# A gated recurrent block with routed experts: the sixth block of tokens moved ahead of the experts, and the last block's finish rearranged

### What does this kernel compute?

```python
xn = _layernorm(x)
# branch s
h = _rmsnorm(xn, ln1_w)
x_in = h @ w_in.T
gate = sigmoid(h @ w_gate.T)
a = sigmoid(a_param + x_in @ w_a.T)
y = gate * _hawk_scan(x_in, a)        # new = a*state + sqrt(1 - a*a + 1e-8)*x_in, over time
r = xn + y @ w_out.T
h2 = _rmsnorm(r, ln2_w)
s = r + silu(h2 @ w_mlp_gate.T) * (h2 @ w_mlp_up.T) @ w_mlp_down.T
# branch g: 8 experts of inner width 352, the best 2 for each token, and a shared one of 176
top_v, top_i = top_k(xn @ gate_w, 2)
combine = softmax(top_v) placed at top_i
d[e] = silu(xn @ Wg[e]) * (xn @ Wu[e]) @ Wd[e]
shared = silu(xn @ Sg) * (xn @ Su) @ Sd
g = silu(sum_e combine[e] * d[e] + shared)
return x + s * g
```

### What does the change do?

Six blocks instead of five run ahead of the experts. The first five keep their loop form on ScalarE and VectorE, and block 5 is written out behind it. Block 6 then comes directly after the experts, and block 7 last.

The whole input is loaded back into `x_back` by one DMA, and VectorE adds it for every block (`add_x`), where a GpSimd DMA did for seven of the eight.

Block 7's two rows per token from `moved` are summed into a buffer of their own, `last_results`, laid over `wd_sb`. VectorE adds them to the shared expert's result straight from PSUM (`last_shared`), ScalarE takes the SiLU, VectorE multiplies it by `s_tok` and adds the input; when the MLP's result is there, it is multiplied by the same SiLU and added, in two halves, each half stored by a DMA of its own. The last block's shared down projection moves from ahead of the MLP's up projection into it, and the SiLUs, gates and additions of blocks 0 to 6 lie inside blocks 6 and 7 in a new order. Declarations of semaphores are left out here.

```diff
     QT = NT // 4
-    FRONT = 5
+    FRONT = 6
...
         passed = carve(room, routing, [P, TILES, E])
-        x_back = room[:, 0 : BLK].rearrange("p (t d) -> p t d", d=P)
+        x_back = room[:, 0 : NT * P].rearrange("p (t d) -> p t d", d=P)
+        last_results = wd_sb[:, :, :].rearrange("p e i -> p (e i)")[:, 0:BLK].rearrange("p (t d) -> p t d", d=P)
...
             sp.wait_ge(experts_known, 1)
-            sp.dma_start(x_back[:, :, :], xt[:, NT - BT :, :]).then_inc(x_again, 16)
+            sp.dma_start(x_back[:, :, :], xt[:, :, :]).then_inc(x_again, 16)
...
-            for f in range(NB):
-                if f < NB - 1:
-                    sp.wait_ge(gated[f], 16)
-                else:
-                    sp.wait_ge(last_gated_done, 1)
-                sp.dma_start(ot[:, f * BT : (f + 1) * BT, :], shared[:, f * BT : (f + 1) * BT, :]).then_inc(out_stored, 16)
-            sp.wait_ge(out_stored, 16 * NB)
+            def store(t0, t1):
+                sp.dma_start(ot[:, t0:t1, :], shared[:, t0:t1, :]).then_inc(out_stored, 16)
...
+            for f in range(NB - 1):
+                sp.wait_ge(final_done, f + 1)
+                store(f * BT, (f + 1) * BT)
+            for h in range(2):
+                sp.wait_ge(final_done, NB + h)
+                store((NB - 1) * BT + h * BT // 2, (NB - 1) * BT + (h + 1) * BT // 2)
+            sp.wait_ge(out_stored, 16 * (NB + 1))
...
-            def add_x(f):
-                pool.wait_ge(product_done, f + 1)
-                pool.dma_start(shared[:, f * BT : (f + 1) * BT, :], xt[:, f * BT : (f + 1) * BT, :],
-                               accum_op=ALU.add).then_inc(gated[f], 16)
...
                 add_results(f, 1)
-            for c in range(2):
-                add_results(FRONT, c)
-            for f in range(2):
-                add_x(f)
+            pool.dma_start(
+                last_results[:, :, :], moved[(NB - 1) * BLK : NB * BLK, :].rearrange("(t p) d -> p t d", p=P)
+            ).then_inc(last_loaded, 16)
...
                 add_results(NB - 2, c)
-            for f in range(2, 5):
-                add_x(f)
-            for c in range(2):
-                add_results(NB - 1, c)
-            for f in range(5, NB - 1):
-                add_x(f)
+            pool.wait_ge(last_loaded, 16)
+            pool.dma_start(
+                last_results[:, :, :], moved[TOK + (NB - 1) * BLK : TOK + NB * BLK, :].rearrange("(t p) d -> p t d", p=P),
+                accum_op=ALU.add,
+            ).then_inc(last_loaded, 16)
...
-            def mlp_up(b, ahead, shared_end):
+            def mlp_up(b, ahead):
...
                     if j == 2:
-                        if shared_end:
-                            shared_down(b)
+                        shared_down(b)
...
                 if alone:
-                    pe.wait_ge(shared_done, b + 1)
+                    pe.wait_ge(last_step, 1)
...
                     turn_h2(b)
-                if not ahead:
-                    shared_down(b)
-                mlp_up(b, ahead, shared_end=ahead)
+                mlp_up(b, ahead)
...
             pe.wait_ge(e_out_done, TILES + 3)
-            run_block(FRONT, projected=1)
-            for b in range(FRONT + 1, NB - 2):
-                run_block(b)
-            run_block(NB - 2, ahead=1)
+            run_block(NB - 2, ahead=1, projected=1)
...
-            def run_block(b, ahead=2, first=0, finals=(), split=0):
+            def run_block(b, ahead=2, first=0, split=0):
...
                             rec_gate(q)
-                for f in finals:
-                    silu_final(f)
                 if not ahead:
-                    take_shared(b)
-                    silu_final(NB - 3)
-                    silu_final(NB - 2)
+                    for f in range(2, 4):
+                        silu_final(f)
...
                         up_weight_hi(b, n - (SC + 2))
+                    if ahead == 1 and n == SC + IC - 1:
+                        silu_final(0)
...
                             take_shared(b)
+                        else:
+                            for f in range(4, NB - 1):
+                                silu_final(f)
...
             run_block(0, first=1)
-            with act.Fori(1, FRONT) as b:
+            with act.Fori(1, 1 + E // 2) as b:
                 run_block(b, split=1)
+            for b in range(1 + E // 2, FRONT):
+                run_block(b)
...
-            run_block(FRONT)
-            silu_final(0)
+            run_block(NB - 2, ahead=1)
             silu_final(1)
-            run_block(NB - 2, ahead=1, finals=[2])
-            silu_final(3)
-            silu_final(4)
             run_block(NB - 1, ahead=0)
-            silu_final(NB - 1)
+            act.wait_ge(last_step, 1)
+            act.activation(shared[:, NT - BT :, :], shared[:, NT - BT :, :], ACT.Silu).then_inc(silu_f_done, 1)
...
-            def run_block(b, ahead=2, before=1, early_gates=(), late_gates=(), state_free=None, split=0):
+            def add_x(f):
+                rows = slice(f * BT, (f + 1) * BT)
+                dve.wait_ge(product_done, f + 1)
+                dve.wait_ge(x_again, 16)
+                dve.tensor_tensor(shared[:, rows, :], shared[:, rows, :], x_back[:, rows, :], ALU.add).then_inc(
+                    final_done, 1
+                )
...
+            def run_block(b, ahead=2, before=1, state_free=None, split=0):
...
                 middle(b)
-                for f in early_gates:
-                    gate(f)
+                if not ahead:
+                    gate(1)
+                    add_x(1)
...
                 make_h2(b)
+                if not ahead:
+                    make_s(b - 1)
...
                 shared_act(b, 1)
-                if before:
+                if before and ahead:
...
                     make_h(b + 2)
-                for f in late_gates:
-                    gate(f)
+                if not ahead:
+                    gate(2)
+                    add_x(2)
...
                     make_y(b + 1)
+                if not ahead:
+                    gate(3)
                 mlp_product(b, 1)
+                if not ahead:
+                    add_x(3)
+                    last_shared()
+                    gate(4)
+                    add_x(4)
...
                         up_weight_lo(b, j - 2)
+                    if not ahead and j == IC - 1:
+                        gate(5)
...
             dve.wait_ge(zeroed, 16 * -(-TILES // BLANKS))
-            with dve.Fori(1, FRONT) as b:
+            with dve.Fori(1, 1 + E // 2) as b:
                 run_block(b, split=1)
+            dve.wait_ge(up_lo_done, E)
+            for b in range(1 + E // 2, FRONT):
+                run_block(b)
...
+            def last_shared():
+                dve.wait_ge(sh_out_done, NB)
+                dve.wait_ge(last_loaded, 32)
+                dve.tensor_tensor(shared[:, NT - BT :, :], bytok[:, :].rearrange("p (t d) -> p t d", d=P),
+                                  last_results[:, :, :], ALU.add).then_inc(last_step, 1)
...
-            run_block(FRONT, state_free=tiles_stored)
-            run_block(NB - 2, ahead=1, early_gates=[0], late_gates=[1, 2])
-            run_block(NB - 1, ahead=0, early_gates=[3, 4], late_gates=[5])
+            run_block(NB - 2, ahead=1, state_free=tiles_stored)
+            gate(0)
+            add_x(0)
+            run_block(NB - 1, ahead=0)
+            add_x(5)
             gate(NB - 2)
-            make_s(NB - 1)
-            gate(NB - 1)
-            dve.wait_ge(product_done, NB)
-            dve.wait_ge(x_again, 16)
-            dve.tensor_tensor(shared[:, NT - BT :, :], shared[:, NT - BT :, :], x_back[:, :, :], ALU.add).then_inc(
-                last_gated_done, 1
-            )
+            add_x(NB - 2)
...
+            last = slice(NT - BT, NT)
+            dve.wait_ge(silu_f_done, NB)
+            dve.tensor_tensor(s_tok[:, last, :], s_tok[:, last, :], shared[:, last, :], ALU.mult).then_inc(last_step, 1)
+            dve.wait_ge(last_step, 2)
+            dve.tensor_tensor(s_tok[:, last, :], s_tok[:, last, :], x_back[:, last, :], ALU.add).then_inc(last_step, 1)
+            dve.wait_ge(mlp_out_done, NB)
+            for h in range(2):
+                part = slice(NT - BT + h * BT // 2, NT - BT + (h + 1) * BT // 2)
+                mlp = bytok[:, h * BLK // 2 : (h + 1) * BLK // 2].rearrange("p (t d) -> p t d", d=P)
+                dve.tensor_tensor(shared[:, part, :], mlp, shared[:, part, :], ALU.mult).then_inc(last_step, 1)
+                dve.wait_ge(last_step, 4 + h)
+                dve.tensor_tensor(shared[:, part, :], shared[:, part, :], s_tok[:, part, :], ALU.add).then_inc(
+                    final_done, 1
+                )
```

More of the change, by code:

```diff
@@ L287, in gated_recurrent_moe_kernel @@
         product_done = sem("product_done")
-        last_gated_done = sem("last_gated_done")
         up_hi_done = sem("up_hi_done")
@@ L353, in gated_recurrent_moe_kernel @@
```

(4 more changed lines are left out.)

### What did one profiled run look like?

The page is one execution under the profiler, slowest core; times in us unless marked ns, Lnnn a source line. Parts: engine busy times, 40 slices in busy tenths (PEclk is TensorE's granted clock), DMA queues, the critical chain, the costliest instruction groups (busy, mean ns, idle before and its releaser), DMA issues.

```text
span 396.4 us, 7598 instructions
## 1 busy us (share of the span) xinstructions
PE 347.9 (88%) x2246; PEld 316.1 (80%) x2247; DVE 248.5 (63%) x596; ACT 225.6 (57%) x487; POOL 187.1 (47%) x184
## 2 busy tenths in 40 slices
PE   2895759999899998299999999999999998997792
PEld 2784548878788886299999999999999987877682
DVE  5958789696978969045545545555555459587323
ACT  2899363757668594055555555555555465784540
POOL 6000007787887878224444444444444459213331
PEclk9878797999999999589999999999999999999978
DMA  8999500114131331302212221222222029955938
GB/s 229 302 241 213 99 0 16 48 42 120 47 113 42 82 104 47 74 22 68 69 54 66 68 64 56 67 67 55 65 67 67 34 36 156 115 79 83 173 46 154
DMA packets 53780, 35.16 MB, mean 89 GB/s; under 512 B 5600, under 2 KB 51472, under 8 KB 53760
## 3 DMA queue, kind: packets, MB, share of 16 engines
q1 hardware_dynamic: 36480, 19.44, 21.0%
q0 software_dynamic: 16464, 14.95, 18.6%
q10 hardware_dynamic: 816, 0.52, 0.4%
HBM read 19.16 MB, written 15.74 MB: 88 GB/s over the span
## 4 chain that ended last, share of the span: by engine, by line
PE 49%; POOL 20%; DVE 11%; ACT 9%; issue 7%; DMA 2%; ACTq 0%; DVEq 0%; SPq 0%
POOL slots L472 20%; PE pair L795 12%; PE pair L778 6%; PE pair L786 6%; PE pair L780 6%; PE pair L779 6%; PE turned L760 2%; PE bytok L639 2%; PE bytok L677 2%; DVE state L1192 2%; ACT xn L874 2%; DMA rec_room<-in_L_attn_w_a_dram 1%; PE pair L539 1%; PE pair L541 1%; PE pair L540 1%
## 5 line engine op out<-in xcount | busy, mean ns | idle before, releaser
L472 POOL DMA_INDIRECT slots<-xn,slot_i x64 | 79.9, 1248 | 73.0 <-DVE slot_i L1346 53.9
L495 POOL DMA_INDIRECT moved<-state,room x71 | 68.3, 961 | 91.2 <-DVE state L1538 91.2
L1530 DVE TENSOR_TENSOR act_e<-rec_room,pair 128x352 f32<-128x352 f32 x71 | 37.0, 521 | 46.4 <-ACT rec_room L1044 46.4
L795 PE MATMUL pair<-wd_sb,rec_room 128*128 x426 | 59.1, 275 | 0.7 <-ACT rec_room L1048 0.7
L795 PEld LDWEIGHTS pair<-wd_sb,rec_room 128*128 128x128 f32 x426 | 56.4, 191 | 0.9 <-issue 0.9
L1048 ACT ACTIVATE rec_room<-pair 128x384 f32<-128x384 f32 x71 | 34.9, 492 | 37.6 <-PE pair L786 37.5
L778 PE MATMUL pair<-up_hi,part_hi 128*128 x142 | 52.7, 371 | 0.0
L1044 ACT ACTIVATE rec_room<-pair 128x352 f32<-128x352 f32 x71 | 33.0, 465 | 33.1 <-PE pair L780 31.9
L780 PE MATMUL pair<-up_hi,part_lo 128*128 x142 | 46.5, 328 | 0.0
L779 PE MATMUL pair<-up_lo,part_hi 128*128 x142 | 46.2, 325 | 0.0
L956 ACT ACTIVATE act_room<-pair 128x512 f32<-128x512 f32 (+1 forms) x48 | 28.7, 598 | 29.7 <-PE pair L541 28.7
(11 more groups left out here) (167 smaller groups left out, 745.7 us busy)
## 6 DMA issues: line engine op xcount, KB each, us to landing
room<-slots SPq DMA_DIRECT2D x71, 65.0 KB, 1.8
slots<-results SPq DMA_DIRECT2D x10, 455.0 KB, 9.6
results<-moved POOLq DMA_DIRECT2D x16, 256.0 KB, 6.7
room<-in_L_attn_x_dram SPq DMA_DIRECT2D x9, 256.0 KB, 4.5
out_dram<-results SPq DMA_DIRECT2D x8, 256.0 KB, 2.9
results<-in_L_attn_x_dram POOLq DMA_DIRECT2D x7, 256.0 KB, 5.8
results<-in_L_ffn_Wg_dram SPq DMA_DIRECT2D x8, 176.0 KB, 2.7
results<-in_L_ffn_Wu_dram SPq DMA_DIRECT2D x8, 176.0 KB, 3.1
```

The lines of the kernel that those rows point to most:

```text
L472: pool.indirect_dma_start(slots, bass.IndirectOffsetOnAxis(ap=slot_i[:, c, t : t + 1], axis=0), xn[:, t, 0:ROW], None).then_inc(scattered[ ...
L495: pool.indirect_dma_start(moved, bass.IndirectOffsetOnAxis(ap=x_tile[:, t % RING, P : P + 1].bitcast(I32), axis=0), y_tile[:, t % 4, :], N ...
L795: last = pe.matmul(pair[2][:, 1, 0:P], actT[:, j % 2, c * P : (c + 1) * P], wd_flat[:, bass.ds(e * (EC * P) + c * P, P)], start=(c == 0), ...
L1530: dve.tensor_tensor(act_e[:, j % 2, 0:I], silu_e[:, j % 2, :], pair[j % 2][:, 1, 0:I], ALU.mult).then_inc(e_act_done, 1)
```

### How long did it take before?

| | |
|---|---|
| time, median of 3 runs | 398.62 us (398.3 to 398.9) |
| time of the profiled execution | 398.18 us |
| its span | 396.4 us |
| mean granted clock of TensorE | 0.948 |
| TensorE (PE) busy | 347.9 us, 88% |
| VectorE (DVE) busy | 248.5 us, 63% |
| ScalarE (ACT) busy | 225.6 us, 57% |
| GpSimd (POOL) busy | 187.1 us, 47% |
| chain that ended last | PE 49%, POOL 20%, DVE 11%, ACT 9%, issue 7%, DMA 2% |
| scatter into `slots`, L472, 64 DMAs | 79.9 us busy |
| `results<-moved`, 16 DMAs of 256 KB | 6.7 us median from issue to landing |
| `results<-in_L_attn_x_dram` (adds the input), 7 DMAs of 256 KB | 5.8 us median |
| `out_dram<-results`, 8 DMAs of 256 KB | 2.9 us median |

### What was predicted before the run?

TensorE was taken to bound the kernel on both sides of the experts, except while idle ahead of them and in the chain at the end. 398.6 - 8.5 - 4.3 + 0.5 = 386.3, stated as 386.0 us, range 382.5 to 390.5.

### What happened to the run time?

Faster: a run takes 4.1% less time than it did.

| | before | after |
|---|---|---|
| time, median of 4 runs | 398.76 us (398.3 to 400.9) | 382.91 us (380.7 to 384.7) |
| profiled execution, its span | 398.18, 396.4 us | 380.69, 378.9 us |
| mean granted clock | 0.948 | 0.977 |
| TensorE, VectorE, GpSimd busy | 347.9, 248.5, 187.1 us | 341.9, 253.9, 176.3 us |

The ratio is 0.959 (95% interval 0.9528 to 0.9651): 16.3 us faster, which on 398.62 us makes 382.3 us. The forecast was 386.0 us with a range of 382.5 to 390.5. The direction is right; the gain is 3.7 us larger than forecast, and 382.3 us lies just outside the range (the median as measured, 382.91 us, just inside). The profiled run of the changed kernel is the fastest of its four, with the highest clock; the other three took 382.7 to 384.7 us.

A forecast was written before the change was run, and what follows sets the result against it.

The forecast's parts named there:

- TensorE is idle for 7.72 us until the first tile is loaded, and the block fills that: Ahead of the experts: block 5 fills TensorE's wait for the first sorted tile; 6.5 of 7.72 us counted.
- 2 us of low clock: Ahead of the experts: about 2 us more gained for products that ran at the low clock.
- two steps ahead of block 7's middle: Ahead of block 7's middle: two steps counted as a cost of 0.5 us against the gains.
- The handover: At the first sorted tile: still costs a little, so 6.5 of the 7.72 us were counted.
- The up products no longer wait for the shared down product: Last block: MLP's up product skips that 3.46 us wait, parts run below 0.43 us; TensorE done some 4.5 us earlier.
- VectorE then becomes the limit: Last block: gates and additions of blocks 1 to 6 bound the end, so only part of TensorE's 4.5 us passes on.
- The finish shrinks to halves, and the last store is smaller: Behind the MLP's down product: three whole steps (2.2 us) become halves; about 4.3 us together with the last block's gain.
- GpSimd's queue delivers blocks 6 and 7 so late that the end is held: Behind the experts: late rows hold the last MLP product over 12 us, about 400 us; chance of slower 0.03.

### Why the gain was 16.3 us and not the 12.6 forecast

The main cause is the sixth block ahead of the experts, worth 10.2 us. From the moment at which GpSimd's scatter may begin to block 7's middle, the three profiled kernels with five blocks ahead took 304.70, 304.13 and 303.40 us, and the five with six ahead 293.58 to 294.19, mean 293.9. The timed runs agree: with only this block put back behind the experts and the new finish kept, the kernel took 392.7 us, 9.8 us more than the 382.9 of the changed kernel. Where it comes from is seen at the first product of the experts. It comes 105.4 to 105.9 us behind the scatter's start with five blocks and 118.7 to 119.0 with six, 13.15 us later, although the block adds 21.8 us of work there: the difference, 8.6 us, was TensorE's wait for the scattered tiles. Behind the experts' first product 23.4 us go: some 22.0 for the block, and 1.4 since the first products no longer run at a low clock (0.50 in the 5 us behind the first tile with five blocks ahead, 1.00 with six).

Point by point:

- "TensorE is idle for 7.72 us until the first tile is loaded, and the block fills that": right in mechanism, too small in size. The forecast took 6.5 us of idle time and 2 us of low clock, less 0.5 for two steps ahead of block 7's middle, 8.0 us in all against 10.2 measured. The low clock gave 1.4 to 1.6. The idle time was the mis-sized term: the forecast counted 6.5 us, and 8.6 were won. Two things made it too small. The handover cost little (TensorE's wait for VectorE's step on the first tile grew from 0.69 to 1.50 us), and 7.72 us was one profile's. There the clock was at 0.51 from 60 to 65 us, in block 0, which delayed TensorE's blocks by some 1.7 us (from the scatter's start to block 1's middle 11.8 us, where six of the other seven profiles have 10.1) but the first tile by only 0.5 (104.65 us from the scatter's start, where the others with five ahead have 104.1). With five blocks ahead and no such dip the wait was 8.95 us. So when an engine waits for another engine's chain, a delay that it had earlier makes its wait look shorter.

- "The up products no longer wait for the shared down product": right, and this order is the largest part of the finish. With the shared down projection alone put back ahead, the changed kernel lost 5.4 us (388.5 us). TensorE is done 4.4 us earlier, counted from the block's middle, where the forecast had 4.5. From the middle to the second of VectorE's four multiplications of the MLP's gate and up projections the kernel before took 18.8 us, the changed one 12.2. The 6.6 us are, by their rows, 3.5 us for the shared product, which now comes later (1.98 us of it at full clock), 1.3 for a shorter wait ahead of the up products, and 1.8 for up products that had run at half the clock (0.43 us where 0.23 is normal).

- "VectorE then becomes the limit": right. From that second multiplication's start to the end of VectorE's last step it now takes 10.5 us, nearly all of it busy with gates and additions, where it took 7.9; so 4.0 of the 6.6 us were left.

- "The finish shrinks to halves, and the last store is smaller": the wrong step. The forecast counted 4.3 us for the finish in all, and the marks show 6.4: 4.0 in block 7 and 2.4 behind VectorE's last step, where the end fell from 4.67 to 2.25 us. Halves explain little of it: with the last steps and the store whole the kernel took 382.7 us, the same within the noise, and the store ended 2.7 us behind VectorE. The forecast read the 4.67 us as the store. The largest part of what was won was a queue: SyncE issues the stores in order, and block 7's stood behind block 6's, which waited for GpSimd's DMA that added the input. Block 7's store was issued 1.5 us after its data was ready. With only that one addition given to VectorE in the kernel before, the store was issued 0.03 us after its data was ready, it ended 3.2 us behind VectorE's last step, and the kernel took 1.6 us less (0.4 to 2.9). The other 0.5 us against a whole store's 2.7 came with block 6's store issued just ahead of it; no run takes that part alone. The Trainium skill (DMA: Bandwidth & Descriptors, Anatomy of one DMA — SWDGE (gpsimd) path) says that a semaphore wait happens on the issuing sequencer, ahead of dispatch. The trace agrees for SyncE's stores: they were issued one behind the other at 392.81 and 393.22 us, though the later one's data was ready at 391.73.

- "GpSimd's queue delivers blocks 6 and 7 so late that the end is held": this did not come in the changed kernel, where block 7's rows were never waited for at the end, but the mechanism is real. With six blocks ahead and GpSimd still adding the input, the kernel took 393.7 us: 11.25 us passed behind VectorE's last step. With those additions on VectorE it took 387.7 us. So moving the input's additions is worth 1.6 us for block 6 alone with five blocks ahead, and 4.9 us for all blocks once only two are left behind the experts.

The sum of the traces: 10.2 us ahead, 4.0 in block 7, 2.4 at the end, 16.6. Against this stands a clock dip at the start of block 7, which the changed kernel's own profile lacks and which three of its variants show (5.4 us for block 6's MLP down product where 3.84 is normal). It is worth 1.6 us when it comes; the timed runs give 16.3 us.

The parts don't add up when taken singly: the new finish with five blocks ahead gave 6.5 us and six blocks ahead with the old finish 5.9, together 12.4, and both at once 16.3. The missing 4 us are those that GpSimd's additions of the input took back: with the old finish the end behind VectorE grew by 6.6 us, against 2.0 us by which its block 7 was shorter than in the kernel before.

On the halves, the Trainium skill (VectorE: DVE Perf Modes, The TRN2 errata) has it that VectorE's operations on data in SBUF pay a fixed extra latency per instruction, so that many small pieces pay it each time. The trace agrees: 0.42 us for 256 columns and 0.69 for 512, so two halves cost 0.15 us more than one whole.

### What carries over to other kernels?

When an engine waits for a long chain on another engine, work moved ahead of that wait costs only what exceeds it; measure the wait from the start of the chain that ends it, not from one profile's idle time. For the end of a kernel, compare the last step's end with the issue of the last store: a store in an in-order queue waits for its predecessors' data too, and an accumulating DMA in front of it is a step of several microseconds (here 4.6 from its issue at 388.22 us to the store that waited for it) that an idle VectorE does in 0.7. Where TensorE pauses ahead of a small product and the clock then falls, putting other products first can return more than the pause: here 5.4 us for a pause of 2.0.

### What did the runs show of the hardware?

The granted clock behind a pause of the same length came out differently from profile to profile. After TensorE had waited 2.15 us ahead of block 6's MLP down product, the product took 3.84 us in two profiles and about 5.4 us in three (the new finish with five ahead, the shared projection first, the whole finish), with a mean granted clock of 0.69 to 0.70 over it; after a wait of 1.8 us it took 3.84 in all three. And the clock was 0.51 from 60 to 65 us in the kernel before's profile, 0.74 in one other and 1.00 in six. Such dips move a profile by 1.6 us, as much as some of the effects here, so stages were compared over several profiles.

In block 7, with the shared product first, TensorE waited 2.0 to 2.7 us ahead of it in five profiles, and the granted clock over that product was 0.57 to 0.83 in every one. With the up products first it waited 1.41 us ahead of them in three profiles, and the clock over them was 1.00 each time. So the new order removed both a part of the wait and the slow products behind it.
